# Two attention phases: softmax denominators from TensorE products with blocks of ones in place of ScalarE's accumulators

### Which function is being tuned?

```python
# causal attention, layer 0 (x is 64 x 128 x 128)
scores = q @ k.T / sqrt(8) + alibi_bias      # -inf above the diagonal
attn = softmax(scores, axis=-1)
x = _layernorm(x + (attn @ v) @ Wo + bo)
# cross attention, layer 1 (ctx_1024 is 64 x 77 x 128)
logits = einsum('bhqd,bhkd->bhqk', query, key_) / sqrt(8)
attn = softmax(logits, axis=-1)
concat = einsum('bhqk,bhkd->bhqd', attn, value)  # heads joined
x = _layernorm(x + concat @ Wo + bo)
```

### What was edited?

The exponentials no longer use the accumulator. For each group of four heads TensorE multiplies the turned exponentials by a block whose first 8 of 32 columns are ones, so that the sums come out in the layout of the weighted values, in the columns beside them; a product with a row of zeros opens both halves of the bank. VectorE inverts the 128 x 128 sums into `scale` and multiplies. Inverting, widening, turning and copying of the 16 sums go. In the cross attention each turn is preceded by a constant product of 128 x 512 bf16 (`keep_warm`) into the bank that the turn then writes; it waits only for that bank. From the second group on, `side` is a second bank for turned weights, alternating with `pT`. The last steps of a sequence are moved one step earlier. GpSimd fills the ones and zeros at the start.

```diff
@@ -173,7 +173,7 @@
     UNITS = G * 4
     SCORES = 4
     LAST = UNITS * NG
-    LATER = 12
+    LATER = 11
     TURNED = 8
     with ExitStack() as stack:
         s = Scope(nc, stack, "ca" if causal else "xa", phases)
@@ -188,10 +188,9 @@
         probs = s.sb("probs", [128, 2, 4, kn])
         probsT = s.sb("probsT", [kn, TURNED, 4 * T])
         neg_max = s.sb("neg_max", [128, SCORES, 4])
-        total = s.sb("total", [128, 2, 4, HG])
-        inverse = s.sb("inverse", [128, 4, HG])
+        ones = s.sb("ones", [kn, HG * (Q + HD)])
+        zero_row = s.sb("zero_row", [1, 2 * T], BF16)
         out_bias = s.sb("out_bias", [1, D])
-        wide = s.sb("wide", [128, H, HD])
         scale = s.sb("scale", [128, T])
         oT = s.sb("oT", [128, T])
         r = s.sb("r", [128, G, D])
@@ -236,10 +235,8 @@
         turned = s.sem("turned")
         copied = s.sem("copied")
         summed = s.sem("summed")
-        inverted = s.sem("inverted")
-        widened = s.sem("widened")
+        ones_ok = s.sem("ones_ok")
         out_bias_ps, out_bias_ok = s.sem("out_bias_ps"), s.sem("out_bias_ok")
-        scaled = s.sem("scaled")
         scale_ok = s.sem("scale_ok")
         normed = s.sem("normed")
         y_done = s.sem("y_done")
@@ -273,6 +270,16 @@
 
             for group in needs:
                 group.wait(engine)
+
+        FREE_SIDE = UNITS * (NG - 1)
+
+        def turn_bank(n):
+
+            return side if n >= FREE_SIDE and n % 2 else pT
+
+        def turned_there_last(n):
+
+            return n - 2 if n >= FREE_SIDE + 2 else FREE_SIDE - 1 if n == FREE_SIDE + 1 else n - 1
 
         def full_slot(g, i):
 
@@ -364,10 +371,12 @@
 
                 def turn(n):
 
+                    after(pe, copied, turned_there_last(n) + 1)
+                    if not causal:
+                        keep_warm(nc, const, turn_bank(n)[:].rearrange("p (h t) -> p h t", h=HG), 1)
                     pe.wait_ge(exped, n + 1)
-                    after(pe, copied, n)
                     for hg in range(HG):
-                        last = nc.tensor.transpose(pT[0:kn, T * hg:T * hg + T], probs[:, n % 2, hg, :], const["ident"][:])
+                        last = nc.tensor.transpose(turn_bank(n)[0:kn, T * hg:T * hg + T], probs[:, n % 2, hg, :], const["ident"][:])
                     last.then_inc(turned, 1)
 
                 def weigh_values(at, hg):
@@ -376,17 +385,18 @@
                     if hg == 0:
                         pe.wait_ge(copied, 4 * at + 4)
                         after(pe, resid, at - 1)
+                    if hg == 0:
+                        nc.tensor.matmul(sums[:, at % 2, 0:2 * T], zero_row[:, 0:128], zero_row[:], start=True, stop=False)
                     for j in range(4):
                         n = 4 * at + j
-                        last = nc.tensor.matmul(sums[Q * j:Q * j + Q, at % 2, 0:T], v[:, g % 2, b, j, Q * hg:Q * hg + Q],
-                                                probsT[:, n % TURNED, T * hg:T * hg + T], start=hg == 0, stop=hg == HG - 1)
+                        nc.tensor.matmul(sums[Q * j:Q * j + Q, at % 2, 0:T], v[:, g % 2, b, j, Q * hg:Q * hg + Q],
+                                         probsT[:, n % TURNED, T * hg:T * hg + T], start=False, stop=False)
+                    for j in range(4):
+                        n = 4 * at + j
+                        last = nc.tensor.matmul(sums[Q * j:Q * j + Q, at % 2, T:2 * T], ones[:, Q * hg:Q * hg + Q],
+                                                probsT[:, n % TURNED, T * hg:T * hg + T], start=False, stop=hg == HG - 1)
                     if hg == HG - 1:
                         last.then_inc(summed, 1)
-
-                def turn_inverses(at):
-
-                    pe.wait_ge(widened, at + 1)
-                    nc.tensor.transpose(sums[:, at % 2, T:2 * T], wide[:].rearrange("p h e -> p (h e)"), const["ident"][:]).then_inc(scaled, 1)
 
                 def project_out(at):
 
@@ -406,14 +416,13 @@
                         score_pair(t + 2)
                     if 0 <= t - 5 < LAST:
                         weigh_values((t - 5) // 4, (t - 5) % 4)
-                        if (t - 5) % 4 == 3:
-                            turn_inverses((t - 5) // 4)
                     if g + 1 < NG and u in at_step:
                         project(g + 1, (g + 1) % 2, at_step[u])
-                    if t % 4 == 3 and 11 <= t < LAST + 11:
+                    if t % 4 == 2 and 10 <= t < LAST + 10:
                         project_out(t // 4 - 2)
 
                 ready(pe)
+                pe.wait_ge(ones_ok, 6)
                 if narrow:
                     pe.wait_ge(narrow.done, 2)
                 nc.tensor.matmul(scores[0:1, SCORES - 1, 0:D], w["bv"][:], w["wo"][:], start=True, stop=True).then_inc(out_bias_ps, 1)
@@ -449,29 +458,19 @@
 
                 def exps(g, u):
 
-                    b, j, n = u // 4, u % 4, UNITS * g + u
+                    n = UNITS * g + u
                     act.wait_ge(maxed, n + 1)
                     after(act, turned, n - 1)
-                    if j == 0:
-                        after(act, inverted, G * g + b - 1)
                     for hg in range(HG):
                         last = nc.scalar.activation(probs[:, u % 2, hg, :], scores[:, n % SCORES, kn * hg:kn * hg + kn], ACT.Exp,
-                                                    bias=neg_max[:, n % SCORES, hg:hg + 1], accum_out=total[:, b % 2, j, hg:hg + 1])
+                                                    bias=neg_max[:, n % SCORES, hg:hg + 1])
                     last.then_inc(exped, 1)
-
-                def copy_scale(at):
-
-                    act.wait_ge(scaled, at + 1)
-                    after(act, normed, at)
-                    nc.scalar.copy(scale[:], sums[:, at % 2, T:2 * T]).then_inc(scale_ok, 1)
 
                 def step(t):
 
                     g, u = t // UNITS, t % UNITS
                     if g + 1 < NG and u - 1 in at_step:
                         evict(g + 1, (g + 1) % 2, at_step[u - 1])
-                    if t % 4 == 1 and 9 <= t < LAST + 9:
-                        copy_scale(t // 4 - 2)
                     if t < LAST:
                         exps(g, u)
                         if u % 2 == 1 and t // 2 < split.chunks:
@@ -528,20 +527,13 @@
 
                     dve.wait_ge(turned, n + 1)
                     after(dve, summed, (n - TURNED) // 4 + 1)
-                    nc.vector.tensor_copy(probsT[:, n % TURNED, :], pT[0:kn, :]).then_inc(copied, 1)
-
-                def invert(at):
-
-                    dve.wait_ge(exped, 4 * at + 4)
-                    after(dve, widened, at)
-                    nc.vector.reciprocal(inverse[:], total[:, at % 2]).then_inc(inverted, 1)
-                    dve.wait_ge(inverted, at + 1)
-                    after(dve, scaled, at)
-                    nc.vector.tensor_copy(wide[:], inverse[:].rearrange("p j h -> p (j h)").unsqueeze(2).to_broadcast([128, H, HD])).then_inc(widened, 1)
+                    nc.vector.tensor_copy(probsT[:, n % TURNED, :], turn_bank(n)[0:kn, :]).then_inc(copied, 1)
 
                 def normalise(at, slot):
 
                     dve.wait_ge(summed, at + 1)
+                    after(dve, normed, at)
+                    nc.vector.reciprocal(scale[:], sums[:, slot, T:2 * T]).then_inc(scale_ok, 1)
                     dve.wait_ge(scale_ok, at + 1)
                     after(dve, y_done, at)
                     nc.vector.tensor_tensor(oT[:], sums[:, slot, 0:T], scale[:], ALU.mult).then_inc(normed, 1)
@@ -570,19 +562,17 @@
                         copy_turned(t - 1)
                     if g + 1 < NG and u - 1 in at_step:
                         evict_k(g + 1, (g + 1) % 2, at_step[u - 1])
-                    if t % 4 == 1 and 5 <= t < LAST + 5:
-                        invert(t // 4 - 1)
-                    if t % 4 == 2 and 10 <= t < LAST + 10:
+                    if t % 4 == 1 and 9 <= t < LAST + 9:
                         normalise(t // 4 - 2, t // 4 % 2)
-                    if t % 4 == 0 and 12 <= t < LAST + 12:
-                        if x_loaded is not None and t == 12:
+                    if t % 4 == 3 and 11 <= t < LAST + 11:
+                        if x_loaded is not None and t == 11:
                             dve.wait_ge(x_loaded, 16)
-                        add_x(t // 4 - 3, (t // 4 - 3) % G)
-                    if u == 9 and g >= 1:
+                        add_x(t // 4 - 2, (t // 4 - 2) % G)
+                    if u == 8 and g >= 1:
                         aggregate(nc, dve, g - 1, stats, mv, halves, stat, parts, aggr)
-                    if g >= 1 and g < NG and 11 <= u < 11 + G:
-                        norm(g - 1, (u - 11,))
-                    if g == NG and u == 11:
+                    if g >= 1 and g < NG and 10 <= u < 10 + G:
+                        norm(g - 1, (u - 10,))
+                    if g == NG and u == 10:
                         norm(g - 1, range(G))
 
                 ready(dve)
```

(5 more changed lines are left out.)

### What did one profiled run look like?

The page is one execution under the profiler, slowest core; times in us unless marked ns, Lnnn a source line. Parts: engine busy times, 40 slices in busy tenths (PEclk is TensorE's granted clock), DMA queues, the critical chain, the costliest instruction groups (busy, mean ns, idle before and its releaser), DMA issues. The chain is left out here.

```text
span 764.6 us, 11374 instructions; the slowest of 8 cores (759.9 to 764.6 us)
## 1 busy us (share of the span) xinstructions
PE 563.5 (74%) x3499; PEld 360.5 (47%) x3499; DVE 564.3 (74%) x1034; ACT 414.9 (54%) x1217; POOL 392.9 (51%) x338
## 2 busy tenths in 40 slices
PE   3688766449895767787877879584756789969895
PEld 1245444225563334465555556453543445535563
DVE  2777945656787048999999999989948465747986
ACT  1488822127463567767676776653412677517452
POOL 3455412204353257889787787768616460403452
PEclk9899957759998878999999889997986685559998
DMA  7750000000000083370716436152000000000000
GB/s 172 208 168 2 2 19 15 1 0 1 1 2 1 28 210 91 144 200 25 220 34 189 103 119 165 58 134 87 1 0 17 1 1 2 1 0 1 2 15 15
DMA packets 20183, 46.98 MB, mean 61 GB/s; under 512 B 6318, under 2 KB 9471, under 8 KB 19354
## 3 DMA queue, kind: packets, MB, share of 16 engines
q1 hardware_dynamic: 20122, 46.25, 21.3%
HBM read 45.46 MB, written 0.79 MB: 60 GB/s over the span
## 5 line engine op out<-in xcount | busy, mean ns | idle before, releaser
L1896 DVE TENSOR_TENSOR_SCAN ss_state_ps<-ss_decay_ps,ss_push 128x512 f32<-128x512 f32 x128 | 150.9, 1218 | 19.9 <-ACT ss_decay_ps L1774 11.3
L2022 POOL TENSOR_TENSOR ss_push<-ss_b_all,ss_drive 128x1024 f32<-128x1024 f32 x64 | 150.5, 2353 | 21.4 <-DVE ss_drive L1494 20.7
L1774 ACT ACTIVATE ss_decay_ps<-ss_delta,ss_neg_a 128x254 f32<-128x254 f32 x256 | 107.7, 463 | 45.8 <-DVE ss_state_ps L1896 42.7
L1907 DVE TENSOR_TENSOR ss_part<-ss_state_ps,ss_c_all 128x1024 f32<-128x1024 f32 x64 | 78.3, 1224 | 2.2
L1585 PE MATMUL ss_y_ps<-ss_folded_part,w_first_ident 128*128 128x256 f32 x128 | 46.2, 446 | 42.2 <-POOL ss_folded_part L2034 42.1
L1589 PE MATMUL ss_y_ps<-ss_part,w_first_ident 128*128 128x256 f32 x256 | 73.7, 416 | 0.0
L2034 POOL TENSOR_TENSOR ss_folded_part<-ss_part 128x256 f32<-128x256 f32 x64 | 46.8, 731 | 48.3 <-DVE ss_part L1907 48.3
L1589 PEld LDWEIGHTS ss_y_ps<-ss_part,w_first_ident 128*128 128x128 f32 x256 | 54.1, 211 | 9.1
L1355 POOL TENSOR_TENSOR em_hid_low<-em_hid,em_hid_high 128x512 f16<-128x512 f32 x24 | 27.7, 1159 | 52.4 <-ACT em_hid_high L1118 51.8
L458 ACT ACTIVATE ca_probs<-ca_scores,ca_neg_max 128x128 f32<-128x128 f32 x128 | 45.6, 402 | 8.4 <-DVE ca_neg_max L524 8.4
L1355 POOL TENSOR_TENSOR gm_hid_low<-gm_hid,gm_hid_high 128x512 f16<-128x512 f32 x24 | 28.0, 1166 | 42.9 <-ACT gm_hid_high L1118 42.4
(11 more groups left out here) (417 smaller groups left out, 1565.2 us busy)
## 6 DMA issues: line engine op xcount, KB each, us to landing
ss_b_all<-bc_dram SPq DMA_DIRECT2D x32, 512.0 KB, 11.0
ss_c_all<-bc_dram SPq DMA_DIRECT2D x32, 512.0 KB, 11.6
w_moe_d_gate<-d_gate SPq DMA_DIRECT2D x1, 1024.0 KB
w_moe_d_up<-d_up SPq DMA_DIRECT2D x1, 1024.0 KB
w_moe_d_down<-d_down SPq DMA_DIRECT2D x1, 1024.0 KB
w_moe_e_gate<-e_gate SPq DMA_DIRECT2D x1, 1024.0 KB, 5.6
w_moe_e_up<-e_up SPq DMA_DIRECT2D x1, 1024.0 KB, 8.6
w_moe_e_down<-e_down SPq DMA_DIRECT2D x1, 1024.0 KB, 10.9
```

The lines of the kernel that those rows point to most:

```text
L1774: last = nc.scalar.activation(seq(decay_at(n)[:, i, :]), seq(delta[:, slot, h, :]), ACT.Exp, scale=neg_a[:, h, CH * c + i:CH * c + i + 1])
L1896: nc.vector.tensor_tensor_scan(flat(state_ps[:, n % SLOTS]), flat(decay_at(n)), flat(push_all[:, n % PUSHES]), 0.0, ALU.mult, ALU.add).the ...
L1907: nc.vector.tensor_tensor(part[:, first:first + 2], state_ps[:], rows, ALU.mult).then_inc(weighted, 1)
L2022: nc.gpsimd.tensor_tensor(push_all[:, first:first + 2], rows, drive[:, slot].unsqueeze(2).to_broadcast([128, 2, CH, N]), ALU.mult).then_in ...
```

### How fast was the old version?

| | |
|---|---|
| median of 3 runs | 767.02 us (766.92 to 790.54) |
| profiled execution, its own time | 766.39 us |
| its span, slowest core | 764.6 us |
| mean granted clock of TensorE, that core | 0.845 |
| busy: PE, DVE, ACT, POOL | 74%, 74%, 54%, 51% |

### What was expected?

Causal attention was taken as bound by nearly full PE, DVE and ACT, the cross attention's second half by PE at half clock. Causal 0, cross attention 13 us less, memsets 1 more: 767 - 13 + 1 = 755 us, range 744 to 780.

### Faster or slower?

The kernel now needs 0.74% less time.

The changed kernel took 761.75 us, the median of 4 runs (760.36 to 774.02), beside 766.97 us before. The ratio is 0.9926, 95% interval 0.9904 to 0.9949: 0.7% faster, where 1.6% was forecast. The ratio is taken without the slow executions, 774.02 us here and 790.54 us of the kernel before. In the profiled execution the four slowest cores stood, for most of the time from 579 to 742 us, at a clock level that the kernel before shows nowhere in its profile.

What follows compares the result with a forecast made beforehand.

Steps and rivals of the forecast that it cites:

- a cross attention whose clock stays at full: Cross attention: TensorE keeps full clock; first 16 steps 1.75 us as before, last 16 about 1.55 instead of 2.1: 9 us.
- the price of the clock: Cross attention: the 32 steps were costed at full clock, 1.75 then about 1.55 us each, with half clock as alternative.
- the sum: Whole kernel: 767 us less 13 from the cross attention plus 1 for Pool's small memsets, 755 us.
- its only alternative, half clock: Cross attention: 0.66 + 0.41 us a step on TensorE for about 20 steps, 788 us; slower by over 2%: 0.13.
- the end of the phase: Cross attention's tail: 2 us gained, as the chain of reciprocal, broadcast copy, turn and ACT copy goes.
- the part that was named: Cross attention: a 512-column constant product per step, about 0.41 us, perhaps half at full clock, expected to keep the clock.
- the sum had 11: Cross attention's 32 steps: 9 us from the last 16 at full clock and 2 more from half-clock steps before.
- the 3 us allowed: Causal attention: PE gains 0.35 us of work a step, ACT loses as much; effect 0, give or take 3 us.
- The 1 us charged to small memsets at each start: Start of each phase: Pool's small memsets cost 1 us; the sum adds 1 us.

### Why the prediction missed

The forecast was 755 us, 12 us less than before, from a cross attention whose clock stays at full. The kernel took 761.75 us, 5.2 us less.

**The main cause: some cores ran at a granted clock of 0.81 for most of the time from 579 to 742 us, and the time is that of the slowest core.** In the profiled execution cores 2, 3, 6 and 7 did, and ended at 757.5 to 759.5 us. The four others, which never showed 0.81, ended at 740.3 to 750.1 us. Take core 7 (759.4 us) and core 0 (749.5 us), which started the cross attention within 0.6 us of each other: core 7 took 77.6 us for it and core 0 74.4, and for the experts behind it, whose code is unchanged, 92.8 and 85.5. That is 3.2 and 7.3 us of the 9.9 us between them. Measured a second and a third time, on two chips, with no profiled core at 0.81 in these stages, the same kernel took 752.01 and 751.73 us beside 767.54 and 767.63, 10 us less than the first time and within 3.3 us of the forecast.

Of the other three executions of the first measurement only mean clocks and spans are known. They look alike: in each, two to four cores lie at a mean of 0.822 to 0.864 and end 11 to 32 us behind the fastest, which lies at 0.892 or above. Which cores these are differs from one execution to the next, so it is not one core that is slow.

**The step that failed** is the price of the clock: the sum took full clock for the 32 steps on all cores and, as its only alternative, half clock. A third level, which began before the changed products of the phase and outlasted it, had no term in it. The 32 steps took 67.9 us at it against 60.3 to 60.6 at full clock, and the experts 7 us more than at full clock, which alone is more than the final gain.

**A second term was off on two of the four other cores: the end of the phase.** The forecast gave 2 us to the steps behind the last exponentials. Where the clock fell to 0.50 at 655 to 659 us and stayed there for 10, they took 8.2 us instead of 11.4; where it fell at 649 us and stayed there for 27, they took 13.7. The second kind is also that of the slowest core in the profile of the second measurement (748.4 us).

**What set 0.81 off stays open, but it was not TensorE's changed work in the cross attention.** The level began at 579.4 to 581.3 us, in projections that the change leaves as they were; on core 2 the first constant product came at 586.8 us and the first product with ones at 596.8, and the causal attention had ended 470 us before. In the changed kernel's third measurement two cores had it for 15 us from 174 us on, in the first mixture of experts, which is unchanged too; none of the six other profiles taken after the first measurement shows it. The kernel before was profiled once, without 0.81, so that it never has the level isn't shown either.
**The clock is what the change gives, as forecast, but not by the part that was named.** Before, 49 to 69 us of the cross attention passed at 0.50; in the changed kernel 3 to 20 us. The forecast gave this to the constant product of 512 columns. With that product alone added to the kernel before, it took 758.09 us beside 767.54, so the product can do it. But left out of the changed kernel it isn't missed: 748.51 and 749.55 us without it beside 752.01 and 751.73 with it. With the denominators by products with ones as the only part, no constant product and no second bank, the kernel took 752.07 us; on core 4 the clock stood at 1.00 from 600 to 640 us, where the kernel before had a mean of 0.82 and then 0.59. So in the changed kernel the constant product is only a cost: the 32 steps took 60.0 to 60.6 us with it and 57.2 to 57.7 us without it on one chip, about 0.1 us a step. The forecast had priced it at 0.41 us, "perhaps half of it at full clock"; the 0.41 was already measured in a phase at full clock, where one takes 379 ns (634 at 0.50).

**What the denominators give beyond the clock is small and only partly located.** The kernel before with only the constant product took 758.09 us, the changed one on that chip 752.01. In that kernel ScalarE was busy for 18.70 of 20 us in the second half of the cross attention, 29.6 us of the phase with accumulator reads, yet its 32 steps took only 1.4 to 2 us more than the changed kernel's. With the products with ones in place of the constant one, and one bank in both, they took 58.0 to 58.9 us instead of 62.0. The rest depends on the core. On the slowest ones the cross attention took 74.1 us with the constant product alone and 74.4 in the changed kernel, and the difference stood ahead of it, 6 us of it by the end of the causal attention. On the median core the causal attention's last statistics started at 108.3 and 105.9 us, and the cross attention took 74.1 and 68.6 us, mostly for what follows the last exponentials (12.1 and 8.2).

**Right in size, and partly by luck:** with no core at 0.81 in the cross attention or behind it, the gain was 15.5 and 15.9 us where the sum had 12. The 32 steps gave about what was forecast: 72.5 to 60.4 us on the median core, 12 us where the sum had 11, though split otherwise. The first 16 steps had taken 2.3 us each before, not 1.75, and took 2.0; the last 16 went from 2.2 to 1.8 us, not from 2.1 to 1.55. The cross attention also began some 3.5 us earlier on the median core (592.4 us before, 589.1 and 588.9 after), for which the sum had nothing; where that comes from is only known for the 1.8 us of it that the causal attention gained, inside the 3 us allowed. The 1 us charged to small memsets at each start (and added once) did not show: the first causal exponential came 0.3 us later in the first measurement's profile and at the same time in the second's. The sum had no term for the reciprocal of 128 x 128 sums, 948 ns against 280 ns for a product of the same shape; it stands on VectorE once in four steps.

### What carries over to other kernels?

In a stretch where TensorE is hardly ever idle and the clock is still at half, more work on TensorE can cost less than nothing. Here one constant product a step, added to the kernel before and nothing else changed, took the cross attention from 83.9 us on the median core to 74.1 on every core, as the time at half clock fell from 63 us to 16 to 20. Prefer useful products to constant ones; try the kernel without the constant ones before keeping them. In a program on all cores, look at every core's granted clock before reading a small change as a small effect: a core at 0.81 ended 9.9 us behind one at 1.00 that had started the phase at the same time, nearly twice the measured gain, and the level stood through stages that the change never touched. To find what sets a level off, look at what ran when it began: here that ruled out two suspects which three runs meant to tell them apart had left standing.

### What did the runs show of the hardware?

- A stretch with TensorE busy for 19.10 of 20 us stood at 0.50 (kernel before, core 4, 640 to 660 us).
- The changed kernel took 761.75, 752.01 and 751.73 us in three measurements, the kernel before 766.97, 767.54 and 767.63 us beside it: the measurements agree on one kernel and differ by 10 us on the other.
- VectorE's reciprocal of 128 x 128 f32 out of PSUM took 948 ns.
- The constant product with zeros in place of the mask changed nothing where 0.81 was absent: 752.22 against 752.01 us.
